# Output stage of a graph network: the products with the normalised inputs moved to its head, one loop for head rows, transposes and products of the sums

### What is the reference?

```python
def _mlp(x, W1, b1, g, be, W2, b2):
    hdn = x @ W1 + b1
    hdn = _ln(hdn) * g + be
    hdn = jax.nn.relu(hdn)
    return hdn @ W2 + b2
...
alpha = ex / den[dst]
m = alpha[..., None] * v
out = jax.ops.segment_sum(m, dst, num_segments=N).reshape(N, OUT)
out = _mlp(jnp.concatenate([out, h], axis=-1), no_W1, no_b1, no_g, no_be, no_W2, no_b2)
return out + h
```

### Which lines change?

The ten products with the normalised inputs are issued first in the stage, before the small products. VectorE takes their results in five places between its own steps (`take_xn`). What is left becomes one loop: head rows of tile t, transposes of tile t-1, product of the sums of tile t-2. The product of the sums now goes to the bank pair `px`, and VectorE adds it (`add_sums`) from inside its loop, three tiles behind. No operation is added or taken away.

```diff
--- before.py
+++ after.py
@@ -1886,6 +1886,13 @@
                 dve.memset(ed_i[:, :, :], -1).then_inc(f["pad"], 1)
                 dve.memset(sq_f[:, 0:1], 0.0)
                 dve.memset(sq_f[:, K2:K2 + 1], 0.0)
+
+                def take_xn(first, last):
+                    for t in range(first, last):
+                        dve.wait_ge(f["xn_ps"], t + 1)
+                        dve.tensor_tensor(mlp.hs[:, t, :], px[t % 2][0:P, :], B1[:, 0, :], ALU.add).then_inc(f["xn_h"], 1)
+
+                take_xn(0, 4)
                 dve.wait_ge(f["ends"], 16 * (GC + 5))
                 step(dve.tensor_tensor(sq_f[:, 1:K2], sq_i[:, 1:K2], sq_i[:, 0:K2 - 1], ALU.not_equal))
                 dve.tensor_copy(ed[:, :, :], ed_i[:, :, :])
@@ -1900,15 +1907,18 @@
                 step(dve.tensor_tensor(tail[:, :], tail[:, :], ed[:, :, 1], ALU.mult))
                 step(dve.scalar_tensor_tensor(tail[:, :], tail[:, :], -float(2 * N), ed[:, :, 0], ALU.mult, ALU.add))
                 dve.wait_ge(f["iota"], 1)
+                take_xn(4, 5)
                 step(dve.tensor_copy(nf[:, :], ni[:, :]))
                 for t in range(T):
                     for h in range(2):
                         last = dve.tensor_scalar(OT[:, t, h, :], nf[:, sl(t)], tail[:, h:h + 1], None, ALU.is_equal)
                 last.then_inc(f["head"], 1)
+                take_xn(5, 7)
                 for t in range(T):
                     for h in range(2):
                         last = dve.tensor_scalar(OH[:, t, h, :], nf[:, sl(t)], env.headf[:, h:h + 1], None, ALU.is_equal)
                     last.then_inc(f["head"], 1)
+                take_xn(7, T)
                 dve.wait_ge(f["weight_ps"], 1)
                 step(dve.tensor_copy(W4[:, :, :], px[0][0:CR, 0:4 * NH].rearrange("p (n h) -> p n h", h=NH)))
                 dve.tensor_scalar(W4[:, 2:4, :], W4[:, 2:4, :], -1.0, None, ALU.add).then_inc(f["weight"], 1)
@@ -1931,6 +1941,12 @@
                 step(dve.tensor_scalar(one[:, :, :], one[:, :, :], -1.0, 1.0, ALU.mult, ALU.add))
                 heads = lambda a: a.rearrange("p (h d) -> p h d", h=NH)
                 wide = lambda a: a.unsqueeze(2).to_broadcast([P, NH, HD])
+
+                def add_sums(t):
+                    dve.wait_ge(f["ps"], t + 1)
+                    dve.wait_ge(f["xn_h"], t + 1)
+                    dve.tensor_tensor(mlp.hs[:, t, :], mlp.hs[:, t, :], px[t % 2][0:P, :], ALU.add).then_inc(mlp.s["hs"], 1)
+
                 for t in range(T):
                     a = A[:, t, 0:D]
                     if t >= 2:
@@ -1939,14 +1955,12 @@
                     dve.wait_ge(f["head_ps"], t + 1)
                     dve.wait_ge(f["nodes"], t + 1)
                     step(dve.tensor_tensor(a, a, pp[t % 2][0:P, :], ALU.add))
-                    dve.wait_ge(f["xn_ps"], t + 1)
-                    dve.tensor_tensor(mlp.hs[:, t, :], px[t % 2][0:P, :], B1[:, 0, :], ALU.add).then_inc(f["xn_h"], 1)
                     step(dve.tensor_tensor(heads(a), heads(a), wide(den[:, t, :]), ALU.mult))
                     dve.tensor_tensor(a, a, bv[:, t % 2, :], ALU.add).then_inc(f["agg"], 1)
-                for t in range(T):
-                    dve.wait_ge(f["ps"], t + 1)
-                    dve.wait_ge(f["xn_h"], t + 1)
-                    dve.tensor_tensor(mlp.hs[:, t, :], mlp.hs[:, t, :], pp[t % 2][0:P, :], ALU.add).then_inc(mlp.s["hs"], 1)
+                    if t >= 3:
+                        add_sums(t - 3)
+                for t in range(T - 3, T):
+                    add_sums(t)
                 mlp.dve(dve)
                 for t in range(T):
                     dve.wait_ge(mlp.s["y"], T + t + 1)
@@ -1990,6 +2004,13 @@
                         last = pe.transpose(pa[t % 2][:, sl(k)], A[:, t, sl(k, 128)], env.ident[0:P, 0:P])
                     last.then_inc(f["tr"], 1)
 
+                for t in range(T):
+                    if t >= 2:
+                        pe.wait_ge(f["xn_h"], t - 1)
+                    for k in range(KC):
+                        last = pe.matmul(px[t % 2][0:P, :], xnT[:, k, sl(t)], W1[:, KC + k, :], start=(k == 0), stop=(k == KC - 1))
+                    last.then_inc(f["xn_ps"], 1)
+                pe.wait_ge(f["xn_h"], T)
                 pe.wait_ge(f["peak"], 2)
                 by_piece = pk[:, :].rearrange("h (p c s) -> h c s p", c=2, s=2)
                 for n in range(4):
@@ -2007,27 +2028,28 @@
                     for h in range(2):
                         last = pe.matmul(pa[0][0:P, t * NH:(t + 1) * NH], OH[:, t, h, :], H[:, h, D:QW], start=(h == 0), stop=(h == 1))
                 last.then_inc(f["sums_ps"], 1)
-                for t in range(T):
+                def head_sums(t):
                     if t >= 2:
                         pe.wait_ge(f["agg"], t - 1)
-                        pe.wait_ge(f["xn_h"], t - 1)
                     for h in range(2):
                         last = pe.matmul(pp[t % 2][0:P, :], OH[:, t, h, :], H[:, h, 0:D], start=(h == 0), stop=(h == 1))
                     last.then_inc(f["head_ps"], 1)
-                    for k in range(KC):
-                        last = pe.matmul(px[t % 2][0:P, :], xnT[:, k, sl(t)], W1[:, KC + k, :], start=(k == 0), stop=(k == KC - 1))
-                    last.then_inc(f["xn_ps"], 1)
-                    if t >= 2:
-                        flip(t - 2)
-                flip(T - 2)
-                flip(T - 1)
-                for t in range(T):
+
+                def sums_product(t):
                     pe.wait_ge(f["aggT"], t + 1)
                     if t >= 2:
                         pe.wait_ge(mlp.s["hs"], T + t - 1)
                     for k in range(KC):
-                        last = pe.matmul(pp[t % 2][0:P, :], aT[:, k, sl(t)], W1[:, k, :], start=(k == 0), stop=(k == KC - 1))
+                        last = pe.matmul(px[t % 2][0:P, :], aT[:, k, sl(t)], W1[:, k, :], start=(k == 0), stop=(k == KC - 1))
                     last.then_inc(f["ps"], 1)
+
+                for t in range(T + 2):
+                    if t < T:
+                        head_sums(t)
+                    if 1 <= t <= T:
+                        flip(t - 1)
+                    if t >= 2:
+                        sums_product(t - 2)
                 mlp.pe(pe, ln)
 
 
```

### What does the profiler show before the change?

One profiled execution on the slowest core, in us unless ns is written; L12 is line 12 of the kernel. 1 busy time (PEld: TensorE's weight loads), 2 busy tenths in 40 slices (PEclk: granted clock), 3 DMA queues, 4 the chain that ended last, 5 costly groups with the idle time before them and its releaser, 6 DMA issues. The chain is left out here.

```text
span 2730.2 us, 38899 instructions
## 1 busy us (share of the span) xinstructions
PE 2505.9 (92%) x10706; PEld 1536.1 (56%) x10706; DVE 1851.6 (68%) x4420; ACT 1424.5 (52%) x3864; POOL 1113.5 (41%) x887
## 2 busy tenths in 40 slices
PE   5999899999669999999997999999999989969869
PEld 3564348644346666666654666666666646544453
DVE  6473744342568888888887999999999932343582
ACT  1110311101158888888896888888888810001310
POOL 6777310000056666666653666666666510010000
PEclk9998998899779999999998999999999999869888
DMA  7000122021255555555554554444444320050001
GB/s 235 2 2 2 48 51 73 0 88 34 52 131 149 145 145 146 145 147 147 147 146 119 112 111 100 96 96 97 96 96 96 80 61 1 0 76 0 1 1 38
DMA packets 281703, 225.90 MB, mean 83 GB/s; under 512 B 181860, under 2 KB 225634, under 8 KB 281623
## 3 DMA queue, kind: packets, MB, share of 16 engines
q0 software_dynamic: 157760, 135.99, 19.7%
q1 hardware_dynamic: 121800, 82.53, 13.4%
q10 hardware_dynamic: 2063, 6.40, 0.8%
HBM read 203.63 MB, written 62.11 MB: 97 GB/s over the span
## 5 line engine op out<-in xcount | busy, mean ns | idle before, releaser
L1766 PE MATMUL pey<-W2Ek,erT 128*125 128x512 f16 x2040 | 471.9, 381 | 0.0
L1766 PE MATMUL pey<-W2Ev,erT 128*125 128x512 f16 x2040 | 468.4, 379 | 0.0
L1481 POOL DMA_INDIRECT hg<-hidden_k,srci x170 | 212.7, 1251 | 457.9 <-POOLq L1258 384.6
L1766 PEld LDWEIGHTS pey<-W2Ek,erT 128*125 128x125 f16 x2040 | 270.4, 136 | 146.3 <-DVE erT L1521 9.9
L1766 PEld LDWEIGHTS pey<-W2Ev,erT 128*125 128x125 f16 x2040 | 272.3, 136 | 136.1 <-DVE erT L1521 0.2
L1481 POOL DMA_INDIRECT hg<-hidden_v,srci x170 | 209.4, 1231 | 238.3 <-DVE ehs L1510 221.5
L1488 POOL DMA_INDIRECT eqg<-queries,dsti x170 | 209.6, 1233 | 213.3 <-DVE logits L1553 212.1
L1679 ACT ACTIVATE esq<-ehs 125x512 f32<-125x512 f32 x340 | 213.6, 628 | 134.4 <-DVE ehs L1510 134.3
L1510 DVE TENSOR_TENSOR ehs<-peh,hg 125x512 f32<-125x512 f32 x340 | 235.0, 691 | 70.9 <-PE peh L1748 58.1
L1494 POOL DMA_INDIRECT aggregate<-etot,scati x170 | 232.5, 1368 | 69.6 <-issue 51.7
L1690 ACT ACTIVATE er<-pet,edge_bev,edge_gv 128x125 f32<-128x125 f32 x680 | 251.2, 448 | 0.0
(11 more groups left out here) (388 smaller groups left out, 4250.2 us busy)
## 6 DMA issues: line engine op xcount, KB each, us to landing
ef<-in_edge_attr SPq DMA_DIRECT2D x340, 64.0 KB, 4.7
edr<-in_dst SPq DMA_DIRECT2D x170, 61.0 KB
counts<-shared ACTq DMA_DIRECT2D x1, 3750.0 KB, 13.1
aggregate<-shared SPq DMA_DIRECT2D x1, 2937.0 KB, 20.7
shared<-counts SPq DMA_DIRECT2D x10, 273.4 KB
counts<-cnum,cidx POOLq DMA_INDIRECT x170, 2.6
hg<-hidden_k,srci POOLq DMA_INDIRECT x170, 5.7
eqg<-queries,dsti POOLq DMA_INDIRECT x170, 5.4
```

The costliest lines, as they stand in the source:

```text
L1481: g.indirect_dma_start(out=hg[:, u % RB, :], out_offset=None, in_=tab[mode][:, :], in_offset=bass.IndirectOffsetOnAxis(ap=env.srci[:, c:c ...
L1766: last = pe.matmul(py[u % 2][0:P, :], rT[:, u % RB, r, sl(k)], W2[:, w2, k, :], start=(k == 0 and r == w2), stop=(k == KC - 1 and r == 1))
```

### How long did it take before?

| | us |
|---|---|
| time, median of 3 runs (2727.71 to 2730.76) | 2729.47 |
| the profiled execution's own time | 2731.9 |
| its span in the profile | 2730.2 |
| PE busy in the span (92%) | 2505.9 |
| DVE busy in the span (68%) | 1851.6 |
| ACT busy in the span (52%) | 1424.5 |

### Faster or slower?

Faster: a run takes 0.78% less time than it did.

| | before | after |
|---|---|---|
| time, median (lowest to highest) | 2730.11 us (2727.71 to 2730.88), 4 runs | 2708.61 us (2706.34 to 2709.84), 4 runs |
| ratio of the times | | 0.9922, 95% interval 0.9905 to 0.9939 |
| span of the profiled execution | 2730.2 us | 2705.7 us |
| first VectorE instruction of the stage | 2391.74 | 2388.38 |
| last add of the sums to `hs` begins | 2529.28 | 2503.98 |

The kernel is 21.5 us faster by the medians, and the stage is 21.9 us shorter.

The account below looks back on a forecast made before the run. After waits at its head the stage was taken as bound by TensorE. 34.4 + 3.5 - 4 - 2.5, about 31 us less, minus about 6 us for the low clock, left 25 to 28 us: 2702 us, range 2695 to 2709.

Parts of the forecast that it names:

- The idle time filled: Stage head: ten input products, about 34.4 us, leave the loop; about 25 us of them fill TensorE's idle time.
- The clock falls among the small products: Small products, 17 us of busy TensorE, never raised the clock, so it was expected to fall among them.
- The price of the low clock: Second small group takes 8.5 us again and first head rows run slow, giving back about 6 us.
- full-clock sum: Whole stage before any clock loss: 34.4 + 3.5 - 4 - 2.5, about 31 us less.
- The idling forecast beside it: After the small products: denominators and first sums take some 6 us more, giving 2 to 3 us of new TensorE idling.
- harmless for VectorE: Merged loop: VectorE's five operations of 0.69 us per tile against TensorE's 5.6 us, so VectorE doesn't bind.
- The way to the other side: Stage head: clock also falls there, input and small products run slow in series, 35 us longer, about 2736 us; slower 0.02.

### Why was the prediction right about the direction and only just about the time, and which term it had too small?

Stage times here run from VectorE's first instruction of the output stage to the start of its last add to `hs`, each read from one execution: 137.5 us before, 115.6 after, a gain of 21.9 us (21.5 us by the medians of the kernel). Rows of a product are the partitions that its two operands fill, the 85 or 128 ahead of "x512" in the timeline.

**What set the outcome.** TensorE bounds the output stage from the small products on, and it had waited 25 us at the stage's head. The change puts 34.4 us of products with the normalised inputs there, and the first large group of small products starts only 12.5 us later, so 21.9 us of them fill idle time. That is the size of the whole gain: behind it the clock took 6.4 us and gave back 1.6 and 3.5, a wait of 1.3 us went, and these cancel. The gain is kept only because products on 128 rows stay in the loop behind and bring the clock back. Both parts are needed. The medians show it: moving the input products alone made the kernel 3.1 us faster (ratio 0.9985, interval 0.9975 to 0.9994), merging the loops alone changed nothing (0.9996, interval 0.9986 to 1.0006), and the two together gave 21.5 us.

**The forecast and the sum under it.** The forecast of 2702 us, a gain of 27.5 us on 2729.5, was 6 us too large; the measured 2708.61 lies 0.4 us inside the stated range of 2695 to 2709, and that it does is in part luck. The prediction's own terms add up to 34.4 + 3.5 - 4 - 2.5 - 6 = 25.4 us, so its 2702 us stood above its sum, and the sum above the 21.9 us of the trace.

**The idle time filled: right.** The prediction put the end of the input products 35 us into the stage and the start of the first large group of small ones at about 37 us. They ended after 35.0 us, and the group began after 37.1 us. Its remark that about 25 us of the products fill idle time is 3 us more than these two times allow, but its sum goes by the times. With ten tiles of such products added to the kernel before, and none taken out of its loop, the group began 11.2 us later for 34.6 us of work, so 23.4 us fitted into idle time; the kernel was 8.4 us slower, as the higher clock gave back about 3.5 us of the rest.

**The clock falls among the small products: right, but it falls earlier.** In the changed kernel the granted clock was 1.00 until about 2427.2 us and 0.50 from then on, 1.7 us into the first large group. The prediction gave that group the full clock, 4.3 us; it took 7.00 (before: 8.58). The second group took 8.55 us as before, as forecast. The Trainium skill (TensorE: Matmul & The Clock Gate, What's actually happening) gives two levels, 1.2 and 2.4 GHz, and the values 0.50 and 1.00 of these stretches agree.

**The price of the low clock: too small.** This is the term that missed. The prediction gave back 6 us in all: the second small group, and the first head rows run slow. The trace shows about 13.4 us against its full-clock sum: 2.7 in the first small group, 4.3 in the second (a group at full clock estimated as half of the 8.58 and 8.55 us) and 6.4 behind them. In the loop the clock came back 13 us after the first head rows, where it had been 7 before. Three tiles of head rows and two of transposes then took 11.9 us from the end of the small groups to the first product of the sums, against 6.0 us of work at full clock (an estimate: 3 x 1.72 + 2 x 0.43), and that product 0.5 us more than the later ones.

**The idling forecast beside it did not come.** The prediction took off 2.5 us in which TensorE would wait for the denominators and first sums. In the trace the slow head rows filled that time and TensorE did not wait, and a 1.3 us wait that it had had ahead of the products of the sums went too, for which the prediction had no term. With 31.4 us at full clock, 13.4 paid and 2.5 and 1.3 not paid, the sum comes to 21.8 us, against 21.9 measured. Compared with the kernel before, 34.4 us of input products and the 1.3 us wait leave the loop, the 3.5 us that the low clock had cost there are gone, and 6.4 us are paid anew: 32.8 us less. The small groups end 10.9 us later, which leaves the 21.9 us.

**Why it came back late.** The head rows' products have 85 rows. Before, the first product on 128 rows stood 3.5 us behind the start of the loop, and the clock rose 3.4 us after it began; after, it stands 12 us behind, and the clock rose 1.1 us after it began. With zeros appended to make the head rows' products 128 rows, in the changed kernel, the clock rose 2.8 us after their start and the stage took 112.3 us instead of 115.6. TensorE then waited 1.3 us for VectorE ahead of the first product of the sums, part of the idling that had been forecast. The 112.3 us are a gain of 25.3 us on the stage before, close to the prediction's sum. By the medians it shows less surely: the ratios to the kernel before are 0.9910 and 0.9922, and their intervals overlap.

**Why the merge matters.** The prediction called the merged loop harmless for VectorE, which was right, and gave it no gain. Without the merge, head rows and transposes ran alone for 43 us at a clock of 0.50, 4.24 us per tile, although TensorE was busy for all of a 24 us stretch of it. The same loop with head rows on 128 rows ran at 1.00 and took 2.65 us per tile; the stage fell from 132.9 to 119.7 us. So of the 17.3 us that the merge saves (132.9 against 115.6), 13.2 come back by the rows and the clock alone, without a merge. With 128 rows in both, the merge still saves 7.4 us (119.7 against 112.3). No run takes that rest apart, but the trace of the unmerged loop has TensorE waiting for VectorE for 4.9 us in all, and the clock falls once more ahead of the products of the sums, which take 35.99 us instead of 34.50. The Trainium skill (same page and section) says that the gate goes by how busy TensorE has been. The trace of the slow loop shows a limit to reading this off the busy column: 24.00 us of 24.00 busy and a clock of 0.50. Here the measurement decides.

**The way to the other side.** A time of 2736 us, if the clock also fell at the stage's head, did not come: TensorE paused for only 1.12 us there and kept 1.00.

**What stays open.** Placing wide products between the small ones didn't hold the clock: with the input products of the last two tiles cut into eight pieces, one behind every eight small instructions, the clock fell with the first piece and the stage took 9.1 us longer than in the changed kernel. A denser mix wasn't tried. That the added rows brought the clock back is shown for products of 512 columns in this loop, with zeros in both operands at once; which operand matters, and why, is not shown.

### What carries over to other kernels?

When independent products are taken out of a loop to fill an earlier wait, look at what remains: if only products on part of the rows and short ones are left, the granted clock of the stretch can stay at 0.50 for the whole loop, and most of the gain goes back (3.1 us were left of 21.5). Read the clock column beside the busy column: a stretch that is busy throughout can run at half speed. Two changes that are worth 3 us and nothing alone can be worth 21 us together, so a part that measures as nothing isn't yet refuted.

### What did the runs show of the hardware?

- Products of 85x512 with 125x125 transposes between them, issued almost without a pause for 43 us, left the clock at 0.50; the same products over 128 rows, 43 of them zeros, raised it after 2.9 us and kept it up through the tiles although TensorE now paused for 0.24 us in each. The 10.4 us of 85x512 products alone at that loop's start stood at 0.50 too.
- Eight products of 128x512, two instructions each, among groups of eight small instructions did not keep up a clock that stood at 1.00: each took 1.81 to 2.05 us in the timeline, and one with its eight small instructions 3.4 us from start to start.
- Once products on 128 rows ran back to back the clock rose after 3.4 us in the kernel before, 1.1 us in the changed one and 2.0 us with the extra products at the head. These are estimates, in which work at 0.50 takes twice as long: each is twice what the first tile's eight instructions (5.29, 4.14 and 4.60 us) took beyond the 3.60 us of later tiles.
